# The second pair's surprises made at once in attention step 0, its tail one step later, MLP norms first in their step, three constant products

**Profile.** How to read it: one execution, slowest core, us unless ns; L and a number is a source line. 1 busy time by engine, 2 the same in 40 slices (tenths; PEclk the granted TensorE clock), 3 DMA queues, 4 the chain that set the end, 5 groups by cost and what they waited for, 6 DMA issues and landing times.

```text
span 721.7 us, 12124 instructions
## 1 busy us (share of the span) xinstructions
PE 617.3 (86%) x4239; PEld 502.9 (70%) x4239; DVE 521.8 (72%) x1371; ACT 297.3 (41%) x615; POOL 233.9 (32%) x288
## 2 busy tenths in 40 slices
PE   3999798797797856999999899999999979998554
PEld 2678677566675744688787777887787767986434
DVE  6687866756949891787859939976599387664965
ACT  1434324313243214424464357445743555454341
POOL 1376601644555114422134004301331042112332
PEclk9999899758999788999999999999999999999796
DMA  5400000000000000000000000000000000000000
GB/s 161 173 1 2 1 1 0 1 0 1 1 1 1 1 0 1 1 1 2 1 1 1 2 1 1 1 1 2 0 2 15 2 1 1 1 16 1 1 15 15
DMA packets 7409, 7.81 MB, mean 11 GB/s; under 512 B 1206, under 2 KB 6838, under 8 KB 7222
## 3 DMA queue, kind: packets, MB, share of 16 engines
q1 hardware_dynamic: 7350, 7.04, 3.1%
HBM read 5.47 MB, written 1.57 MB: 10 GB/s over the span
## 4 chain that ended last, share of the span: by engine, by line
PE 56%; DVE 30%; issue 7%; ACT 4%; POOL 2%; DMA 0%; POOLq 0%; DVEq 0%; SPq 0%; ACTq 0%
PE PS L1559 5%; PE PS L1507 4%; PE PS L1670 4%; PE PS L1642 3%; PE PS L1612 3%; PE PS L1586 3%; PE PS L1613 2%; PE PS L1619 2%; PE PS L1651 2%; PE PS L1668 2%; DVE LBD L479 2%; PE PS L1681 2%; DVE bst L402 2%; PE PS L1798 2%; PE PS L1490 2%
## 5 line engine op out<-in xcount | busy, mean ns | idle before, releaser
L1034 POOL TENSOR_TENSOR LBD<-LBD 128x130 f32<-128x130 f32 x32 | 16.7, 521 | 201.2 <-DVE LBD L680 201.2
L1670 PE MATMUL PS<-kT,R 128*128 128x65 f32 x512 | 72.1, 263 | 2.0 <-POOL LBD L1036 1.6
L1670 PEld LDWEIGHTS PS<-kT,R 128*128 128x128 f32 x512 | 67.9, 191 | 7.5 <-issue 6.2
L673 DVE TENSOR_TENSOR R<-PS,w_a 128x512 f32<-128x512 f32 x64 | 41.1, 684 | 42.9 <-PE PS L1642 42.9
L652 DVE SCALAR_TENSOR_TENSOR LAT<-PS,LXc 128x512 f32<-128x512 f32 x64 | 41.2, 685 | 38.7 <-ACT LXc L1222 38.6
L1215 ACT ACTIVATE LXc<-PS 128x512 f32<-128x512 f32 x64 | 38.2, 597 | 53.2 <-PE PS L1612 44.3
L1507 PE MATMUL PS<-LXc,LTb 128*128 128x128 f32 (+1 forms) x384 | 53.1, 280 | 0.0
L1507 PEld LDWEIGHTS PS<-LXc,LTb 128*128 128x128 f32 x384 | 49.3, 198 | 1.8 <-POOL LXc L971 0.5
L1154 ACT COPY LTb<-PS 128x256 f32<-128x256 f32 x80 | 28.8, 374 | 52.8 <-PE PS L1490 52.7
L976 POOL TENSOR_TENSOR LXc<-LBD 128x128 f32<-128x128 f32 x80 | 37.6, 476 | 34.3 <-DVE LBD L479 32.0
L1559 PE MATMUL PS<-w_gu,YTf 128*128 128x352 f32 x128 | 44.7, 475 | 4.4 <-ACT su L1189 3.0
(11 more groups left out here) (273 smaller groups left out, 1533.8 us busy)
## 6 DMA issues: line engine op xcount, KB each, us to landing
w_b<-pack_b SPq DMA_DIRECT2D x1, 3011.0 KB, 10.4
X<-x SPq DMA_DIRECT2D x4, 256.0 KB, 7.3
y<-X SPq DMA_DIRECT2D x3, 256.0 KB, 2.3
w_a<-pack_a SPq DMA_DIRECT2D x1, 322.5 KB, 4.8
zscr<-pows SPq DMA_DIRECT2D x1, 256.0 KB, 2.0
zscr<-YTf SPq DMA_DIRECT2D x1, 256.0 KB, 2.7
decay_t<-zscr SPq DMA_DIRECT2D x4, 64.0 KB, 2.1
y<-X SPq DMA_DIRECT2D x2, 128.0 KB, 1.8
```

The source lines that it names most:

```text
L673: v.tensor_tensor(SC[:, p % 2, :, h, :], sc, spread(tri, 1, NT), ALU.mult).then_inc(e["sc_ready"], 1)
L1670: ins = t.matmul(to[:, h * DV:(h + 1) * DV], SC[:, p % 2, c, h, :], VV[:, p % 2, c, h, :], start=(c == 0), stop=True, skip_group_check=True)
```

**Starting point.**

- time, median of 3 (lowest to highest): 722.61 us (722.46 to 725.31)
- the profiled execution's own time / its span: 723.53 / 721.7 us
- TensorE products, busy: 617.3 us (86%)
- VectorE busy: 521.8 us (72%)
- ScalarE / GpSimd busy: 297.3 (41%) / 233.9 us (32%)
- chain that ended last, by engine: TensorE 56%, VectorE 30%, issue 7%, ScalarE 4%, GpSimd 2%
- granted TensorE clock, mean: 0.929

**Reference program.**

```python
x = x + attn_a(layernorm(x))      # memory, below
x = x + ffn(layernorm(x))         # fp4 fake quantisation in blocks of 16, silu(gate) * up, down
x = x + attn_b(layernorm(x))      # 16 heads: cumulative k v^T, divided by q . cumulative k; then a gelu MLP
x = x + ffn(layernorm(x))
# one time step of attn_a, for each sequence:
pred = (q_t @ fH + q_t @ sH) * 0.5
err = sum((v_t - pred) ** 2)
u_neu = sigmoid(err) > 0.7                        # the "surprise"
fH = fast_alpha * fH + (1 - fast_alpha) * d_fast  # delta rules of two states
sH = slow_alpha * sH + (1 - slow_alpha) * (i_t > 0.5) * d_slow
ns = ns + u_neu * (nu_t - ns) * 0.1
o = p0 * (q_t @ fH) + p1 * (q_t @ sH) + p2 * ns   # then an rms norm and a projection
```

**Modification.** In the second pair the four `surprise` calls leave the carries; `all_surprises(1)`, one call for all chunks, stands in VectorE's `early(0)`. The neural tail of that pair moves by one attention step on every engine, and the products of `decays(1)` go behind `outputs(0)`. GpSimd's `memories(1)` moves from ahead of the attention to the end of its step 0. The second part of an FFN input's quantisation, `ffn_rounded(1)`, goes behind the third carry. In the steps with an MLP norm, GpSimd makes it ahead of the other norms and VectorE normalises ahead of the rest of `late`. TensorE gets three products of constants into a bank that is free then, between `project(0)` and `project_values(0)`; their results are not read.

```diff
+            def all_surprises(i):
+                v.wait_ge(e["pf_ready"], (i + 1) * TT)
+                step(v.tensor_tensor(t64[:], pf[:, :, 0, :], pf[:, :, 1, :], ALU.add))
+                step(v.scalar_tensor_tensor(t64[:], t64[:], -0.5, kqv[:, i, :, 2 * DS:3 * DS], ALU.mult, ALU.add))
+                step(v.tensor_tensor(t64[:], t64[:], t64[:], ALU.mult))
+                step(v.tensor_reduce(u2[:], t64[:], AX, ALU.add))
...
                 for c in range(NT):
                     carry(i, c)
-                    if c:
-                        surprise(i, c - 1)
                     if i == 0:
+                        if c:
+                            surprise(0, c - 1)
...
                             ffn_exponents(1)
-                            ffn_rounded(1)
                             down_sum(0)
                             attention_norm(0)
                         if c == 2:
+                            ffn_rounded(1)
                             attention_input(0)
                         if c == 3:
                             attention_gain(0)
-                surprise(i, NT - 1)
-                surprised(i)
                 if i == 0:
+                    surprise(0, NT - 1)
+                    surprised(0)
...
             def early(p):
...
                 if p == 0:
+                    all_surprises(1)
+                    surprised(1)
+                if p == 1:
                     neural_inputs(1)
             def late(p):
-                if p == 0:
+                for s in range(B):
+                    if p == NP * s + 9 and s < B - 1:
+                        mlp_input(s)
+                if p == 1:
                     neural_output(1)
                     rms(1)
-                if p == 1:
+                if p == 2:
                     add_memory(1, 0)
                     add_memory(1, 1)
...
-                    if p == NP * s + 9 and s < B - 1:
-                        mlp_input(s)
# GpSimd
                     norm_of("att", 0)
-                    memories(1)
             for p in range(NS):
...
                 summed(p)
+                for s in range(B):
+                    if p == NP * s + 9:
+                        norm_of("mlp", s)
...
                 for s in range(B):
-                    if p == NP * s + 9:
-                        norm_of("mlp", s)
...
                 if p == 0:
+                    memories(1)
+                if p == 1:
                     rms(1)
# ScalarE: growth(1) from step 0 to 1, memory_oT(1, ...) from step 1 to 2
# TensorE
+                    if c == 0 and f == 1:
+                        t.wait_ge(e["x1_ready"], B)
...
+            def filler(bk, n):
+                t.matmul(bk[:, 0:n], ident, w["wv"][:, 0:n], start=True, stop=True)
...
             project(0)
+            for n in range(3):
+                filler(bank(3), S)
             project_values(0)
             for p in range(NS):
                 keys(p)
                 scores(p)
-                if p == 0:
-                    t.wait_ge(e["gu_ready"], 2 * NT)
-                    decays(1)
-                if p == 1:
+                if p == 2:
                     memory_oT(1, 0)
                     memory_oT(1, 1)
...
                 outputs(p)
                 if p == 0:
+                    t.wait_ge(e["gu_ready"], 2 * NT)
+                    decays(1)
+                if p == 1:
                     neural_sums(1)
-                if p == 1:
+                if p == 2:
                     memory_out(1, 0)
                     memory_out(1, 1)
```

**Forecast.** Three engines take turns around the change, VectorE pacing the second pair's carries; from about 326 us TensorE is nearly gapless. A gross gain near 10 us, partly given back in steps 1 and 2, leaves 3.7: 718.9 us, range 714.5 to 723.5.

**After the run.** Change in run time: +0.78%.

The kernel became slower: 729.24 us (median of 8, 727.33 to 731.13) against 724.55 us for the kernel before on the same chip; the ratio is 1.0078, interval 1.0065 to 1.0092. The ratio is the median over all pairs of single executions, so it is not quite the quotient of the two medians.

A forecast was written before the change was run, and what follows sets the result against it.

The forecast's parts named there:

- The third and fourth carries earlier, so that gate/up and the first projection come 2.6 us sooner: Second pair's carries, paced by VectorE: surprises leave and the rounding moves, so fourth carry, gate/up and first projection come 2.6 us earlier.
- The three constant products hold the clock in step 0, about 4 us: Attention step 0: issued in TensorE's 3.35 us gap, they keep the higher clock and halve some 8.5 us of products.
- The mask of step 1 at about 292, before 302.40: Start of step 1's causal masking: step 0 loses 5.3 us of neural tail and gains 3.1 us of whole-pair surprises.
- From the mask of step 1 to that of step 3 about 28 us: 27 of work on VectorE and 1 of waiting: Attention steps 1 and 2, before 21.5 us, take the moved tail; step 3's mask comes at 320.2 instead of 323.89.
- The MLP norms move nothing on the path: Steps with an MLP norm: the norms' new order changes nothing on the path, size 0.
- Against it: the memories ahead of step 1's sums, if the clock also stays low from step 0, 726 us: GpSimd's 7.5 us chain precedes step 1's state sums; with low clock, fillers double and delay values: end about 726 us.

**Why the prediction was wrong.**

Forecast were 718.9 us, 3.7 us faster; measured was a ratio of 1.0078, 5.6 us slower. The main cause is TensorE's granted clock: the change moved or made waits of TensorE so that half-clock stretches fell on long products, about 10 us of them (3.7 on the gate/up products, 6.5 in attention steps 1 and 2), against gains of some 4 us from the three constant products and 2.4 from the norms. Shown by two edits that shorten no engine's work: four more constant products in TensorE's wait of step 1, which let it stay as long as it is, bring the whole change back to a ratio of 0.9999 (from 1.0078); putting the FFN's rounding back ahead of the third carry brings 1.0006; both together 0.9960.

Point by point; a step's mask is the start of its causal masking on VectorE, and times of the two kernels are compared from the first carry on:

- *The third and fourth carries earlier, so that gate/up and the first projection come 2.6 us sooner.* Right for the carries, wrong for what follows. The third carry came 3.5 us sooner, the fourth 3.0, and the gate/up products 1.8 (20.5 us behind the first carry instead of 22.3). But with the rounding moved, TensorE waits three times (2.69, 0.96 and 2.00 us) where it had waited once for 6.16; the clock fell later and lay on the gate/up products, which took 12.2 us with their gaps instead of 8.5. The first projection came 2.0 us later, 4.6 us off the forecast. With the rounding back those products ran at full clock, and the first mask came 4.0 us sooner than in the whole change, although the third and fourth carries came later than there.
- *The three constant products hold the clock in step 0, about 4 us.* Right in mechanism and size: alone, they made the kernel 0.56% faster (0.9944), 4 us.
- *The mask of step 1 at about 292, before 302.40.* The sum does not give that figure: 2.6, 4 and 5.3 us less 3.1 for the surprises are 8.8 us, which puts the mask at 293.6 and the whole change at 2.1 us faster, not 3.7. The 1.6 us more match the tail's inputs, which VectorE made from 290.87 to 292.50 in step 0 of the kernel before and which the sum does not name. The mask came only 5.0 us sooner. From the first projection to it the forecast leaves 17.0 us, and it took 17.8: nearly all of the miss is the late projection. The whole-pair surprises took 3.8 us instead of 3.1.
- *From the mask of step 1 to that of step 3 about 28 us: 27 of work on VectorE and 1 of waiting.* This step failed most. It took 34.5. The work was counted rightly: VectorE was busy for 27.6 us of it, and with the tail alone moved and TensorE kept busy in its waits, the same stretch took 27.4 us. What failed is the 1 us of waiting: VectorE waited 7 us, and the sum had no term for TensorE at half clock. GpSimd's memories, ahead of the state sums, held TensorE for 3.48 us, and then VectorE's long tail for 0.91 us and GpSimd for another 0.74. Compared with the run in which constant products filled the first of these waits, the products behind it took 5.93 us instead of 4.24 up to the next values, and those of step 2 11.25 instead of 6.44 up to the next transposes: 6.5 us of half clock. With that wait filled the whole stretch took 29.3 us, so 5.2 of the 6.3 us too many came back.
- *The MLP norms move nothing on the path.* Wrong, in the change's favour: between the masks of steps 25 and 28 they gain 2.4 us, since the third MLP's transposes stand only one step behind its norm, and TensorE had waited 3.69 us for it. So TensorE was not gapless there, as the prediction had taken it to be from 326 us on; the first MLP's transposes come four steps behind its norm, and nothing is to be had there.
- *Against it: the memories ahead of step 1's sums, if the clock also stays low from step 0, 726 us.* The right place, but bound to the wrong condition. The clock was full from step 0 to that wait (1.00 in the stretches from 283 to 303 us); the low clock came behind the wait.

Taken together: the forecast of -3.7, the late projection 4.6, up to the mask of step 1 another 0.8, from there to the mask of step 3 6.3, and the norms -2.4 make 5.6 us, the measured loss.

A rival did not hold alone: that the wait for GpSimd in step 1 is the whole loss. With the memories back ahead of the attention that wait in step 1 was gone, and the ratio was still 1.0035, because the late tail made TensorE wait 1.33, 1.39 and 0.73 us in step 2, and the clock fell there just as well. Moving only the tail of the kernel before cost 0.47%; with two of those waits filled, 0.07%, with an interval that includes no change at all (0.9994 to 1.0021).

The two repairs do not add in full: 0.79% and 0.72% alone, 1.18% together. With only the rounding put back, the low stretch of step 2 was gone too, though its waits were not touched. And with both repairs the change was no better (0.9960) than the three constant products alone (0.9944): the reordering as a whole gained nothing that these runs show.

What is left open: which waits bring the clock down, and when. In step 2 of the whole change, waits of 0.91 and 0.74 us stood ahead of a low stretch; with the rounding back, waits of 1.14 and 0.73 us at the same place left the clock at 1.00. In nine of ten executions of the kernel with only the moved rounding, the three constant products and the norms' order the mean clock was 0.922 to 0.926, in one 0.938, 5 us faster than any other; the same wait of 3.5 us in step 1 had the low stretch right behind it with the rounding back, and partly in step 2 in the whole change.

**What to carry to other kernels.**

Where an engine with a granted clock waits, price the products behind the wait at both levels, and look what stands there: an earlier start is worth nothing if it moves a low stretch from small products onto long ones. Before work is put ahead of something that TensorE waits for, look whether the wait has products that nobody reads to fill it; here a few of them in free PSUM banks were worth 4 us in one place and 3.3 to 5.7 in another, while the reordering beside them gained nothing. When a repeated stage is judged, look at its tightest instance, not at the first.

**What the runs showed of the hardware.**

The low level came without any long idle stretch. With only the pair's memories put back ahead of the attention, TensorE was busy from 300.5 to 308.3 us, then waited 1.33, 1.39 and 0.73 us with work between, and from about 316.3 to 327 us its products took about double (2.07 us for a group of eight that takes 1.16 at full clock), though it had no gap in that time. The Trainium skill (TensorE: Matmul & The Clock Gate, section "What's actually happening") says that the low rate is the default and that activity releases it; the traces agree as far as they go: with products whose results are not read in the wait of step 1 of the changed kernel, 3.60 us of them, the granted clock was 1.00 in all stretches from 283 to 340 us.
